# Attention and routed experts in one kernel: direct spreading of the first batch's parts, one mask matmul per unit, and PSUM banks dealt 2 and 3

**Profile.** The page is one execution under the profiler, slowest core; times in us unless marked ns, Lnnn a source line. Parts: engine busy times, 40 slices in busy tenths (PEclk is TensorE's granted clock), DMA queues, the critical chain, the costliest instruction groups (busy, mean ns, idle before and its releaser), DMA issues.

```text
span 517.0 us, 9585 instructions
## 1 busy us (share of the span) xinstructions
PE 446.8 (86%) x3353; PEld 248.5 (48%) x3353; DVE 340.0 (66%) x733; ACT 289.6 (56%) x551; POOL 296.5 (57%) x497
## 2 busy tenths in 40 slices
PE   3778999999987877877869779999999999998885
PEld 1344554544444434443425435674666665665332
DVE  4657687765689876675547576665776565666361
ACT  2652377765755565564536556566566565465641
POOL 3530256334432299999998992377674474476640
PEclk9889699999998799799779889999999999999868
DMA  8354075522333233333315345556365654542391
GB/s 213 94 138 128 23 188 155 149 77 73 91 91 97 84 110 109 91 107 98 100 50 152 96 131 140 165 119 150 98 153 130 175 111 102 143 75 50 76 273 31
DMA packets 63738, 59.95 MB, mean 116 GB/s; under 512 B 10370, under 2 KB 52022, under 8 KB 63690
## 3 DMA queue, kind: packets, MB, share of 16 engines
q1 hardware_dynamic: 55874, 55.59, 38.7%
q0 software_dynamic: 6656, 3.38, 5.4%
q10 hardware_dynamic: 1160, 0.37, 0.3%
HBM read 35.16 MB, written 26.90 MB: 120 GB/s over the span
## 4 chain that ended last, share of the span: by engine, by line
PE 57%; POOL 15%; issue 9%; ACT 8%; DVE 8%; DMA 1%; POOLq 0%; ACTq 0%; DVEq 0%
PE bank L1115 12%; POOL slot_rows L768 9%; PE bank L1103 8%; PE bank L1086 8%; PE bank L1161 6%; PE bank L1153 6%; PE bank L1047 5%; POOL probs L804 5%; ACT probs L968 3%; DVE rmax L534 3%; PE bank L1088 3%; PE bank L1068 2%; PE bank L1062 1%; PE bank L1039 1%; PE bank L1135 1%
## 5 line engine op out<-in xcount | busy, mean ns | idle before, releaser
L534 DVE TENSOR_REDUCE rmax<-bank 128x1 f32<-128x384 f32 (+3 forms) x352 | 213.1, 636 | 110.9 <-PE bank L1088 109.9
L968 ACT ACTIVATE probs<-bank 128x512 f32<-128x512 f32 x320 | 185.2, 600 | 146.9 <-PE bank L1103 146.2
L804 POOL TENSOR_SCALAR_AFFINE_SELECT probs<-probs 128x256 f32<-128x256 f32 (+1 forms) x320 | 127.7, 496 | 161.4 <-ACT probs L968 160.3
L1086 PE MATMUL bank<-K,Q 72*128 72x512 bf16 (+3 forms) x512 | 136.7, 307 | 7.6 <-DVE rmax L534 7.6
L1103 PE MATMUL bank<-Q,K 74*128 74x512 bf16 (+3 forms) x512 | 126.2, 309 | 14.6 <-ACT probs L968 13.7
L1115 PE MATMUL bank<-probs,vaug 128*32 128x512 f32 (+3 forms) x1024 | 92.3, 509 | 18.1 <-issue 11.7
L1088 PE MATMUL bank<-maskb,identb 128*128 128x128 bf16 x512 | 99.6, 222 | 0.0
L1103 PEld LDWEIGHTS bank<-Q,K 74*128 74x128 bf16 x512 | 42.6, 100 | 71.2 <-ACT probs L968 36.9
L768 POOL DMA_INDIRECT slot_rows<-xrow,slot x64 | 65.5, 1024 | 13.3 <-issue 10.3
L1115 PEld LDWEIGHTS bank<-probs,vaug 128*32 128x32 f32 x1024 | 35.5, 124 | 77.0 <-issue 67.9
L1086 PEld LDWEIGHTS bank<-K,Q 72*128 72x128 bf16 x512 | 50.3, 98 | 38.8 <-DVE rmax L534 17.9
(11 more groups left out here) (115 smaller groups left out, 395.6 us busy)
## 6 DMA issues: line engine op xcount, KB each, us to landing
Q<-q_dram SPq DMA_DIRECT2D x32, 288.0 KB
K<-k_dram SPq DMA_DIRECT2D x96, 96.0 KB
o_dram<-osb SPq DMA_DIRECT2D x28, 256.0 KB
q_dram<-parts SPq DMA_DIRECT2D x8, 384.0 KB
k_dram<-parts SPq DMA_DIRECT2D x24, 128.0 KB
ffn_rows<-w2s SPq DMA_DIRECT2D x9, 256.0 KB, 3.6
slot_rows<-w2s SPq DMA_DIRECT2D x8, 264.0 KB, 4.1
dsp<-slot_rows SPq DMA_DIRECT2D x8, 264.0 KB, 3.8
```

Of the source, the lines that this page charges most:

```text
L534: v.tensor_reduce(rmax[:, j % 2, :].rearrange("p (h t) -> p h t", t=TS)[:, heads[0]:heads[-1] + 1, qt], bank_a[n % 3][:, 0:len(heads) * ke ...
L804: p.affine_select(out=tile, in_=tile, compare_op=ALU.is_ge, fill=0.0, base=0, pattern=pattern, channel_multiplier=-1).then_inc(s["probs_ma ...
L968: a.activation(probs[:, j % 2, u * 512:(u + 1) * 512], bank_b[u % 2][:], ACT.Exp, scale=SCALE).then_inc(s["exp_done"], 1)
L1086: t.matmul(bank[:, i * keys:(i + 1) * keys], Q[0:MROW, j, h, qt * P:(qt + 1) * P], K[0:MROW, j, h, 0:keys], start=True, stop=False)
```

**Starting point.**

- measured: 518.87 us (516.72 to 519.07)
- the profiled execution: 518.78 us, span 517.0 us
- busy: TensorE, weight loads: 446.8 us (86%), 248.5 us (48%)
- busy: VectorE, ScalarE, GpSimd: 340.0 us, 289.6 us, 296.5 us
- chain that ended last: TensorE 57%, GpSimd 15%, issue 9%, ScalarE 8%, VectorE 8%
- scatters on GpSimd, L768: 64 of 1,024 ns, 65.5 us
- rope product on GpSimd, L751: 16 of 1,303 ns, 20.8 us

**Computes.**

```python
xn = _layernorm(x)
q, k, v = (xn @ Wq, xn @ Wk, xn @ Wv)        # split into 16 heads of 8
q, k = _apply_rope(q), _apply_rope(k)
scores = q @ k.T / 8 ** 0.5                  # per batch and head, causal mask
attn = softmax(scores) @ v @ Wo
# feed-forward: top 2 of 8 experts per token, at most 512 tokens per expert
logits = relu(xn @ rw1 + rb1) @ rw2 + rb2
vals, ids = top_k(logits, 2); probs = softmax(vals)
disp = zeros(8, 512, 128).at[ids, place].add(xn)         # kept tokens only
eo = relu(disp @ ew1 + eb1) @ ew2 + eb2
y = sum over the two choices of eo[ids, place] * probs
out = x + attn + y
```

**Modification.** The first batch's three parts of queries and keys go from SBUF directly to their 72 rows, three copies each, by DMAs on three queues; the other batches still go through DRAM. For batches 0 and 1 a second projection with rearranged weights gives the swapped halves, which ScalarE copied before. A unit of row-maximum scores has one mask matmul for all its heads instead of one per head. These scores have two PSUM banks instead of three, the second scores three instead of two. The router of two batches instead of three runs ahead of the loop, and 7 of the second quad's 11 row-maximum units. The rope sums inside the loop move from GpSimd to VectorE, and so do the sine products, save in turns 0, 1 and 5; for batch 1 sums and splits go to GpSimd. Values are staged in two buffers. Places in the loop are shifted.

```diff
+    AHEAD = 7
-    ROUTED_FIRST = 3
-    ROUTER_AT = [None] * ROUTED_FIRST + [0, 12, 24, 36, 48]
-    EXPERT_AT = [180, 193, 206, 219, 232, 245, 258, 271]
+    ROUTED_FIRST = 2
+    ROUTER_AT = [None] * ROUTED_FIRST + [0, 9, 18, 27, 36, 45]
+    EXPERT_AT = [182, 195, 208, 221, 234, 247, 260, 273]
+    POOL_TURNS = (0, 1, 5)
-    LOGITS, SUM, KEEP = 10, 12, 13
+    ROUTER_HIDDEN, LOGITS, SUM, KEEP = (2, 3, 4, 5), 7, 9, 10
...
-        bank_a = banks[0:3]
-        bank_b = banks[3:5]
+        bank_a = banks[0:2]
+        bank_b = banks[2:5]
...
+        def rows_of_part(w, i, copy):
+            first = i * PARTS * DK + copy if w == 0 else copy * PARTS * DK + i
+            rows = (Q, K)[w][first:first + PARTS * (DK - 1) + 1:PARTS]
+            return rows.rearrange("p j h n -> p (j h) n")
...
+            def spread(w, i):
+                sp.wait_ge(s[("part1", "part2", "part3")[i]], w + 1)
+                for copy in range(PARTS):
+                    sp.dma_start(rows_of_part(w, i, copy), parts[:, w, i, :]).then_inc(s["first_loaded"], 16)
...
-            store_parts(0, 0)
-            store_parts(0, 1)
-            for j in range(QUADS):
-                load_slot(0, j)
+            spread(0, 0)
+            spread(1, 0)
+            spread(0, 1)
+            spread(0, 2)
...
+            def ropes_first(b, w, bank, turned):
+                i = 2 * b + w
+                at_least(dve, s["part3"], i - 1)
+                dve.wait_ge(s["proj_ready"], 2 * i + 1)
+                v.tensor_tensor(rope[:, 2 * w, :], bank[:], cosT[:], ALU.mult).then_inc(s["rope_mul"], 1)
+                dve.wait_ge(s["proj_ready"], 2 * i + 2)
+                v.tensor_tensor(rope[:, 2 * w + 1, :], turned[:], sinT[:], ALU.mult).then_inc(s["sin_mul"], 1)
...
+                            if j < 2 and a == PROJECT + 3 + late and b not in POOL_TURNS:
+                                turn_parts(prep, j)
+                            if j < 2 and a == 9:
+                                rope_total(prep, j)
-                            if j in (1, 2) and a == 8:
+                            if j in (1, 2) and a == 3:
                                 split(prep, j - 1, 1)
-                            if j > 1 and a == 7:
+                            if j > 1 and a == 1:
                                 split(prep, j - 2, 2)
...
-                at_least(pe, s["rowmax_done"], n - 2)
+                at_least(pe, s["rowmax_done"], n - 1)
...
                 for i, h in enumerate(heads):
                     t.matmul(bank[:, i * keys:(i + 1) * keys], Q[0:MROW, j, h, qt * P:(qt + 1) * P],
-                             K[0:MROW, j, h, 0:keys], start=True, stop=False)
-                    ins = t.matmul(bank[:, (i + 1) * keys - P:(i + 1) * keys], identb[:], maskb[:], start=False, stop=True)
-                ins.then_inc(s["a_ready"], 1)
+                             K[0:MROW, j, h, 0:keys], start=(i == 0), stop=False, skip_group_check=True)
+                last = bank[:, 0:len(heads) * keys].rearrange("p (h n) -> p h n", n=keys)[:, :, keys - P:keys]
+                mask = maskb[:].rearrange("p (o n) -> p o n", o=1).broadcast_to([P, len(heads), P])
+                t.matmul(last, identb[:], mask, start=False, stop=True, skip_group_check=True).then_inc(s["a_ready"], 1)
...
-                at_least(pe, s["exp_done"], n - 1)
+                at_least(pe, s["exp_done"], n - 2)
...
+            def project_first(b, w, bank, turned):
+                pe.wait_ge(s["xnT_copied"], b + 1)
+                t.matmul(bank[:], (wqp, wkp)[w][:], xnT[:, b * S:(b + 1) * S], start=True, stop=True).then_inc(s["proj_ready"], 1)
+                t.matmul(turned[:], (wqr, wkr)[w][:], xnT[:, b * S:(b + 1) * S], start=True, stop=True).then_inc(s["proj_ready"], 1)
...
```

More of the change, by code:

```diff
@@ L123, in build @@
         wkp = sb("wkp", [P, C])
+        wqr = sb("wqr", [P, C])
+        wkr = sb("wkr", [P, C])
         wv = sb("wv", [P, C])
@@ L332, in body @@
                         load_o(b - 1)
[L333 to L336, removed]
+                    if j > 1 and prep is not None:
+                        store_parts(prep, j - 2)
                     if j == 2 and b > 0:
@@ L501, in ropes, with turn_parts @@
                 i = 2 * b + w
-                dve.wait_ge(s["swapped"], i + 1)
+                dve.wait_ge(s["swapped"], i - 3)
                 at_least(dve, s["part3"], i - 1)
-                if b == 0 and w == 0:
-                    dve.wait_ge(s["table_loaded"], 32)
                 v.tensor_tensor(rope[:, 2 * w, :], bank[:], cosT[:], ALU.mult).then_inc(s["rope_mul"], 1)
+            def turn_parts(b, w):
+                dve.wait_ge(s["swapped"], 2 * b + w - 3)
+                v.tensor_tensor(rope[:, 2 * w + 1, :], rope[:, 2 * w + 1, :], sinT[:], ALU.mult).then_inc(s["sin_mul"], 1)
+            def ropes_first(b, w, bank, turned):
[5 more added lines that the diff above has]
+                v.tensor_tensor(rope[:, 2 * w + 1, :], turned[:], sinT[:], ALU.mult).then_inc(s["sin_mul"], 1)
             def rope_total(b, w):
@@ L651, in body @@
                 for j in range(QUADS):
+                    if b == 0 and j == 0:
+                        for a in range(AHEAD, NA):
+                            rowmax(0, 1, a)
+                        negate(0, 1)
+                        keep_logits(1)
+                    late = 1 if b == 0 and j == 0 else 0
                     for a in range(NA):
@@ L661, in body @@
                         if prep is not None:
-                            if j < 2 and a == PROJECT + 2:
+                            if j < 2 and a == PROJECT + 2 + late:
                                 ropes(prep, j, bank_o)
-                            if j in (1, 2) and a == 8:
+                            if j < 2 and a == PROJECT + 3 + late and b not in POOL_TURNS:
[3 more added lines that the diff above has]
+                            if j in (1, 2) and a == 3:
                                 split(prep, j - 1, 1)
-                            if j > 1 and a == 7:
+                            if j > 1 and a == 1:
                                 split(prep, j - 2, 2)
@@ L684, in _ @@
             dve.wait_ge(s["qk_loaded"], 32)
-            for w, wp in ((wq, wqp), (wk, wkp)):
-                v.tensor_copy(wp[:].rearrange("p (k i h) -> p k i h", k=2, h=HEADS),
-                              w.rearrange("p (h i k) -> p k i h", k=2, i=DK // 2)).then_inc(s["turned_weights"], 1)
+            for w, wp, wr in ((wq, wqp, wqr), (wk, wkp, wkr)):
+                src = w.rearrange("p (h i k) -> p k i h", k=2, i=DK // 2)
+                v.tensor_copy(wp[:].rearrange("p (k i h) -> p k i h", k=2, h=HEADS), src).then_inc(s["turned_weights"], 1)
+                for k in range(2):
+                    v.tensor_copy(wr[:].rearrange("p (k i h) -> p k i h", k=2, h=HEADS)[:, k], src[:, 1 - k]).then_inc(s["turned_weights"], 1)
             normalise(0)
             moments(1)
-            ropes(0, 0, bank_a[1])
-            ropes(0, 1, bank_a[2])
-            normalise(1)
+            dve.wait_ge(s["table_loaded"], 32)
             for w in range(2):
+                ropes_first(0, w, (bank_a[1], bank_proj)[w], (bank_b[2], bank_o)[w])
                 rope_total(0, w)
@@ L704, in _ @@
             v.tensor_copy(identb[:], ident[:]).then_inc(s["masks_cast"], 1)
-            ropes(1, 0, bank_a[1])
-            ropes(1, 1, bank_a[2])
-            normalise(2)
+            moments(2)
             for w in range(2):
[L709 to L717, removed]
+                ropes_first(1, w, bank_proj, bank_o)
             for a in range(NA):
@@ L720, in _ @@
             negate(0, 0)
-            keep_logits(2)
-            for a in range(NA):
+            normalise(2)
+            keep_logits(0)
+            for a in range(AHEAD):
                 rowmax(0, 1, a)
-            negate(0, 1)
             for b in range(B):
@@ L758, in rope_total, with split @@
                 p.tensor_tensor(rope[:, 2 * w, :], rope[:, 2 * w, :], rope[:, 2 * w + 1, :], ALU.add).then_inc(s["rope_sum"], 1)
+            def split(b, w, k):
+                i = 2 * b + w
+                if k == 1:
+                    pool.wait_ge(s["part1"], i + 1)
+                    p.tensor_tensor(rope[:, 2 * w, :], rope[:, 2 * w, :], parts[:, w, 0, :], ALU.subtract).then_inc(s["rest1"], 1)
+                else:
+                    pool.wait_ge(s["part2"], i + 1)
+                    p.tensor_tensor(parts[:, w, 2, :], rope[:, 2 * w, :], parts[:, w, 1, :], ALU.subtract).then_inc(s["part3"], 1)
             def scatter(i):
@@ L809, in body @@
                             augment(b, (u + 1) // 2)
[L810 to L814, removed]
+                        if prep is not None and j < 2 and u == PROJECT + 2 + (n < NU) and b in POOL_TURNS:
+                            turn_parts(prep, j)
                         for r in range(ROUTED_FIRST, B - 1):
@@ L832, in _ @@
             root(1)
-            turn_parts(0, 0)
```

(128 more changed lines are left out.)

50 lines of the change are left out of this document (23 added, 27 removed).

**Forecast.** TensorE was taken to bound most of the kernel, except the start and the scatters. Sum: 518.9 - 5.5 (start) - 6 (scatters) - 1.5 (mask matmuls) + 2 (new collisions), about 508 us, range 498 to 517.

**Effect.** The edit cost 3.8% of the run time.

The changed kernel takes 535.91 us (median of 4 runs, 534.35 to 541.27) against 517.8 us before, measured beside it: 1.038 times the time, 95% interval 1.033 to 1.043. The forecast was 508 us.

What follows compares the result with a forecast made beforehand.

Steps and rivals of the forecast that it cites:

- The banks: TensorE's wait for ScalarE before second scores, 14.6 us, shrinks by about 5; for VectorE before row-maximum scores, 7.6, grows likewise.
- The start: Without DRAM round trip and ScalarE swap, first row-maximum and second scores at 26 and 40 us; 5 to 6 us gained.
- The scatters: In the scatter stretch, scatters spread over 98 units instead of 89 and rope work mostly leaves GpSimd; 6 us gained.
- The mask matmuls: In the row-maximum scores, columns stay but a third fewer mask matmul instructions save 1 to 2 us.
- The strongest way to the other side: VectorE, taking rope sums and splits besides routing, stops TensorE a unit earlier with two banks; 523 us; slower 0.07.

**Why the prediction was wrong: a bank less stopped TensorE, and the direct way brought the first rows later.**

The main cause of the 18 us is the PSUM bank taken from the row maxima's scores. With three banks for them and two for the second scores again, and all else as changed, the kernel takes 518.98 instead of 535.91 us. The second cause is the direct spreading of the first batch's parts: with the way through DRAM put back alone it takes 525.95 us, and with both put back 510.49 us, below the 518 us of the kernel before.

**The banks were put down as a trade without a balance: 5 us less waiting for ScalarE, 5 us more for VectorE.** This step failed. The wait for ScalarE before second scores went from 13.7 to 0.3 us (the 14.6 us of the prediction are all idle time there) and the wait for VectorE before row-maximum scores from 7.6 to 27.6 us. Two things were missed.

- The two waits are not alike. With two banks for its scores, TensorE waited for ScalarE 1.0 us at most. VectorE does row maxima between rope products, splits and routing steps, and TensorE waited for it up to 2.2 us with three banks and up to 3.3 us with two. A third bank covers such a delay: where a rope product and three routing steps held up two row maxima, TensorE with three banks went on to its next 3.80 us of work, and with two it stood still with that work behind it in the queue.
- The third bank of the second scores brought nothing in return. With two banks each, one unused, the kernel takes 535.8 us, and TensorE waits 18.1 us for VectorE and 9.4 us for ScalarE, together as long as in the changed kernel (27.9 us). What the third bank took off the wait for ScalarE came back as a wait for VectorE.

The price is also more than idle time, and this part is not fully explained. From the first exponential to the last the changed kernel takes 13.5 us more than the one with the banks put back: TensorE is idle 3.6 us longer, and busy 10.0 us longer with the same matmuls. Some of that is the clock: in units 10 to 20 the same 109 matmuls are busy 18.83 us at a granted clock of 0.83 with two banks and 15.68 us at 1.00 with three. All five profiled kernels with two banks show 0.83 there and all three with three banks 1.00, so it goes with the banks. But the clock is not the whole price. With the first batch through DRAM the same change of banks costs 7.4 us between these points, 4.1 idle and 3.3 busy, at a mean clock of 0.95 in both. Busy time also grows when matmuls overlap less than they can (in these traces one of 0.47 us is followed by the next after 0.26 us); how much of the 10.0 us that is was not worked out. What brings the clock down is not shown: a wait of 0.75 us stands before its fall in the changed kernel, one of 0.31 us with two banks each, and with three banks a wait of 1.27 us at the same work passed without one.

**The start was put at 26 us for the first row-maximum score and 40 us for the first second score.** This failed too: they ran at 41.64 and 62.63 us. The prediction takes away the round trip through DRAM and the swap on ScalarE, and puts nothing down for what still has to land before the first score. Through DRAM the rows come quad by quad, and the first score needs one quad, a fourth of the rows. With both causes put back these had landed at 33.7 us, the score ran at 33.84 us, and the last quad landed at 44.8 us. The spread sends all heads with each transfer, and the first score waits for all 2.36 MB, which landed at 41.55 us. So the direct way was faster for all rows and slower for those needed first. Holding back the input loads beside it changed little (first score at 41.42 us, 534.32 us). Why the spread's rate is 126 to 128 GB/s, where loads through DRAM reached 159 to 195 GB/s in such a stretch, was not tried; the mean busy share of the 16 DMA engines was 0.54 to 0.77 during the one and 0.80 or more during the other. The second half of the miss, from the first row-maximum score to the first second score, was put at 14 us and took 21.0 us, at a granted clock of 0.67, after TensorE had stood still for 8.70 us. Both causes have a part in it: with the banks alone put back it took 17.0 us, with the way through DRAM alone 18.9 us, with both 15.5 us.

**The scatters were put at 6 us gained.** The direction was right and the size too small: units 80 to 170 take 106.5 instead of 119.2 us. (The prediction's own 0.08 us a unit, from 1.37 to 1.29, over 89 to 98 units come to 7 or 8 us.) With sine products and rope sums back on GpSimd they take 116.2 us, and the kernel 543.58 us, so most of this gain is the work that left GpSimd. Part of the rest is work that moved to units before 80.

**The mask matmuls were put at 1 to 2 us gained.** They were not tried alone. In units 180 to 280, where TensorE is busy over 95% of the time, the changed kernel takes 157.5 us against 154.2 before, so no gain of theirs is seen there; 3.8 us of that stretch are the rope work, which is dearer on VectorE there, and with it back on GpSimd the stretch takes 153.7 us, 0.5 us less than before.

**The strongest way to the other side named the two banks together with the rope work on VectorE, and put it at 523 us.** The banks were right. The rope work was not: put back on GpSimd alone, the wait for VectorE stays at 27.0 us and the kernel gets slower. Its sum was wrong too: ten waits of 1.2 us and as many new ones are 24 us, which on top of 508 us make 532 us. And it counted waits alone, while TensorE was also busy longer.

**What to carry to other kernels.**

Deal PSUM banks by the longest delay of the engine that empties them, not by the sum of today's waits. Here the stream whose engine has other duties needed its third bank; beside it, a third bank for the stream with the even waits gave nothing. (Whether it would with three banks for both was not tried.) When a wait disappears, add up all waits of that engine before calling it a gain, because it may only have moved. When a transfer is made shorter in steps, ask what the first consumer waits for: a fourth of the rows over a longer way came sooner than all rows over the direct one.

**What the runs showed of the hardware.**

Eighteen transfers of 128 KB from SBUF to SBUF, each onto eight rows, moved 126 to 128 GB/s with no loads beside them, and the 16 DMA engines were busy 0.54 to 0.77 of the time on average. In that run the issue of six of them took 7.74 us on their queue, 1.3 us each, against 0.65 us for each of the first three (1.96 us); in the changed kernel the six took 7.19 us. Not expected either was that the clock can fall after waits of less than a microsecond: in the changed kernel the longest wait shortly before was 0.75 us, and the mean granted clock over 20.10 us from there was 0.83. A wait of 1.27 us at the same work, in the kernel with three banks, passed at 1.00.
